# A decoder layer on one core: expert products woven into the next batch's first attention, the whole scan beside the second attention, weights split in a run of their own, fp32 products in attention

## The chip, the cores and the metric

The kernel runs on one core of a Trainium2 (trn2) chip. The metric is the device time of one execution in microseconds (us); lower is better. A core has five engines with queues of their own that meet only at semaphores: TensorE (PE, matrix products), VectorE (DVE), ScalarE (ACT), GpSimd (POOL) and SyncE (SP, which here only issues DMAs).

## What is computed

Three blocks, each added to x, for 4 batches of 512 rows of 512 numbers, all in fp32:

```python
x = x + _L0_attn_ref(_layernorm(x, axis=-1), ...)        # 32 heads of 16, 8 key groups, no mask
x = x + _L0_xattn_ref(ctx_1024, _layernorm(x, axis=-1), ...)
x = x + _L0_ffn_ref(_layernorm(x, axis=-1), ...)
```

The second block is a selective scan over ctx_1024, gated by x:

```python
x = jnp.einsum('ed,bld->bel', in_proj_w, hidden_states)
u = jax.nn.silu(xc + conv_b[None, :, None])              # xc: causal convolution of x, 4 taps
delta = jax.nn.softplus(jnp.einsum('er,brl->bel', dt_proj_w, dt_lo) + dt_proj_b[None, :, None])
dA = jnp.exp(d_t[..., None] * A)                         # 512 channels, 16 states, 512 steps in time
state = state * dA + (d_t * u_t)[..., None] * B_t[:, None, :]
y_t = jnp.einsum('ben,bn->be', state, C_t)
```

The third is a causal attention with rope (16 heads of 128) and a layer of four experts, of which each row takes two. The kernel computes all four experts for all rows and weights them:

```python
a = _attention(_layernorm(hidden_states, ln1_w, ln1_b), wq, bq, wk, bk, wv, bv, wo, bo)
h = hidden_states + a
hmid = jax.nn.gelu(jnp.einsum('td,edi->tei', x, we1) + be1[None], approximate=False)
eout = jnp.einsum('tei,eid->ted', hmid, we2) + be2[None]
out = jnp.einsum('te,ted->td', comb, eout)
```

## The kernel before

`build` writes each engine's queue by hand; `run` writes one batch and is called for each. The scan depends on ctx_1024 alone, so batch b+1's scan runs inside batch b: first a run with the scan of batch 0 alone, then batch 0 (with `split=True`), then a hardware loop over batches 1 and 2, then batch 3 without a scan. Between the runs stand two barriers with a clearing of all semaphores by POOL (`fresh`).

Products are split: each fp32 operand becomes a bf16 high part (ACT rounds) and a bf16 low part (DVE or POOL subtracts), and `pe3` (lines 355 to 357) adds three bf16 products, high x high, high x low, low x high. The second attention's and the experts' weights are 24 chunks of 128 x 2048. Batch 0 splits them (`chunk_hi`, line 937, ACT; `chunk_lo`, line 1165, POOL), spread over the steps of its second attention and its experts, and stores the pairs to `pair_d`; batches 1 to 3 load them.

A batch goes through:

1. *First attention.* Projections, split in three parts and stacked through DRAM (`stk_d`). Then a loop of passes j: in each of the first 32, four row products (`score_rows`, line 606), whose maxima DVE takes (line 1426); from j = 10 on, 32 times, four column products (`score_cols`, line 618), exponentials on ACT (line 977) and the sums over keys (`key_sums`, line 631, four fp32 products on quarters of the array). DVE normalises each group.
2. *Tail.* Output projection, the next batch's scan inputs (`in_project`, convolution, `x_project`, `dt_project`), the gate on the scan's sum `ys`, and the normalised features `ht` of the third block.
3. *Second attention*, 19 steps, one head a step, pipelined: step s projects q and k of head s (`project`, 24 products, plus V of four heads, 48 products, when s is a multiple of 4), takes scores of head s-1, transposes probabilities of head s-2 (`turn`, line 752) and multiplies head s-3 by V (`values`). In steps 7, 11, 15 and 18 four heads go through the output weights (48 products). DVE applies rope (lines 1542, 1547), takes row maxima (1568) and subtracts low parts of the transposed probabilities out of PSUM (1559) and of V (1532); ACT takes exponentials (1121), scales (1069) and rounds (1093, 1101); POOL adds rope's halves (1237) and subtracts rope's low parts (1247) and the output's (1252).
4. *Router and experts.* A top-2 choice on DVE, then per expert 48 products in (`expert_in`) and 48 out (`expert_out`).

The scan is 32 units (16 states, two halves of the channels). Each takes two decays on ACT (line 1044), an input product on POOL (1225), the scan on DVE (1508), the product with C, which lies in PSUM, on DVE (1516), and the sum into `ys` on POOL (1210). The table `SCAN_BESIDE` puts 24 units into the steps of the second attention (two in a step with V or output products, else one) and two beside each expert.

PE writes first-attention rows, q, k, V, transposed probabilities and output rows to a ring of two PSUM banks (`bank_a`), and waits for whoever empties them; in a step, the next head's projection waits until DVE has subtracted the last transposed probabilities of this one.

## Time and profile before

| | |
|---|---|
| time, median of 3 runs (lowest to highest) | 2989.47 us (2987.04 to 2999.89) |
| the profiled execution: time, span | 2993.32 us, 2991.5 us |
| busy: PE, DVE, ACT, POOL | 75%, 66%, 47%, 44% |
| mean granted PE clock, share of full speed | 0.868 |
| DMA | 205 MB, 69 GB/s on average |

A profile is one execution. "Busy" is the time in which an engine had an instruction under way. A row of the timeline has the start (us from the span's start), the duration (us), engine and line, the operation, what it writes and reads, and in square brackets how long the engine stood idle before it and what released it. PE's granted clock has two levels, 1.2 and 2.4 GHz; 1.00 is 2.4 GHz, 0.84 a mix.

### The profile page before, as it was taken

What the parts mean: (1) busy time and instruction counts of PE and PEld (TensorE: products, weight loads), DVE (VectorE), ACT (ScalarE), POOL (GpSimd) and SP (SyncE); (2) the same over time, 40 slices, a digit from 0 to 9 for tenths busy, and PEclk for the clock granted to TensorE, in tenths of its full rate; (3) what the DMA queues carried; (4) which work ended last, traced back from release to release, by engine and by line L of the source; (5) the groups of instructions that cost most, each with busy time, mean ns of one, the idle gap of its engine ahead of it and who ended that gap; (6) DMA issues with size and microseconds to landing.
All of it is one profiled execution on the core that took longest, in us unless ns stands there. A gap on an engine that the chain in (4) does not pass through costs nothing. (4 is left out here: it accounts for less than half of the span.)

```text
span 2991.5 us, 30438 instructions
## 1 busy us (share of the span) xinstructions
PE 2248.3 (75%) x10301; PEld 1001.1 (33%) x10448; DVE 1960.1 (66%) x2852; ACT 1396.6 (47%) x2456; POOL 1305.9 (44%) x720
## 2 busy tenths in 40 slices
PE   2457866677686696788769688678778778589979
PEld 0112223333342222344444222344434312244444
DVE  3886778877566586777756486777755476465531
ACT  3423664555553166445536145555554326254432
POOL 0572026676666101666647200467656500143321
PEclk9796978899888698899979779899988969799979
DMA  2225032322232501222212501122212221112111
GB/s 84 57 78 112 12 79 72 133 72 105 99 113 99 153 12 16 64 66 76 78 36 78 156 17 15 43 64 78 71 50 85 102 59 15 30 53 71 57 43 43
DMA packets 64462, 205.10 MB, mean 69 GB/s; under 512 B 9696, under 2 KB 25568, under 8 KB 47664
## 3 DMA queue, kind: packets, MB, share of 16 engines
q1 hardware_dynamic: 45872, 169.53, 18.4%
q10 hardware_dynamic: 18432, 33.56, 4.2%
q8 instruction: 87, 1.43, 0.2%
q14 instruction: 71, 0.58, 0.1%
HBM read 160.99 MB, written 37.49 MB: 66 GB/s over the span
## 5 line engine op out<-in xcount | busy, mean ns | idle before, releaser
L1426 DVE TENSOR_REDUCE nm<-PS 128x1 f32<-128x512 f32 x512 | 329.4, 682 | 92.5 <-PE PS L606 82.9
L1225 POOL TENSOR_TENSOR region<-region 128x1024 f32<-128x1024 f32 x128 | 343.4, 2689 | 97.4 <-DMA region<-xd_d 77.8
L977 ACT ACTIVATE region<-PS 128x1024 f32<-128x1024 f32 x256 | 250.7, 1022 | 275.9 <-PE PS L618 275.6
L355 PE MATMUL PS<-ht,pair 128*128 128x512 bf16 x756 | 299.6, 396 | 87.2 <-DVE region L1559 67.0
L356 PE MATMUL PS<-ht,pair 128*128 128x512 bf16 x764 | 303.7, 397 | 8.9 <-DVE region L1559 6.8
L357 PE MATMUL PS<-ht,pair 128*128 128x512 bf16 x760 | 300.9, 396 | 0.2
L1508 DVE TENSOR_TENSOR_SCAN region<-region 128x1024 f32<-128x1024 f32 x96 | 276.2, 2877 | 11.0 <-POOL region L1225 10.6
L1247 POOL TENSOR_TENSOR region<-region 128x512 bf16<-128x512 f32 x128 | 164.5, 1305 | 243.7 <-ACT region L1101 243.7
L606 PE MATMUL PS<-region 96*128 96x512 bf16 x384 | 185.3, 503 | 84.6 <-DMA region<-stk_d 51.7
L1210 POOL TENSOR_TENSOR ys<-ys,region 128x1024 f32<-128x1024 f32 x96 | 235.9, 2459 | 7.0 <-DVE region L1516 7.0
L752 PE MATMUL PS<-identf,region 128*128 128x128 f32 x640 | 115.9, 313 | 162.2 <-ACT region L1069 147.9
L1093 ACT ACTIVATE region<-PS 128x512 bf16<-128x512 f32 (+3 forms) x256 | 101.6, 437 | 287.6 <-PE PS L752 287.5
L1237 POOL TENSOR_TENSOR region<-region 128x512 f32<-128x512 f32 x96 | 131.2, 1371 | 202.0 <-DVE region L1547 201.8
L1198 POOL TENSOR_TENSOR region<-region 128x512 bf16<-128x512 f32 x32 | 38.4, 1199 | 394.3 <-ACT region L966 394.3
L1559 DVE TENSOR_TENSOR region<-PS,region 128x512 bf16<-128x512 f32 (+3 forms) x256 | 115.5, 485 | 136.9 <-ACT region L1093 120.4
L356 PE MATMUL PS<-pair,region 128*128 128x512 bf16 x496 | 192.8, 389 | 7.7 <-POOL pair L1165 7.0
L355 PE MATMUL PS<-pair,region 128*128 128x512 bf16 x504 | 196.0, 389 | 3.0 <-POOL pair L1165 2.2
L1547 DVE SCALAR_TENSOR_TENSOR region<-PS,par,ropet 64x512 f32<-64x512 f32 x256 | 191.9, 750 | 8.3
L357 PE MATMUL PS<-pair,region 128*128 128x512 bf16 x504 | 195.6, 388 | 0.8
L1069 ACT ACTIVATE region<-region,rc 128x128 f32<-128x128 f32 (+3 forms) x256 | 122.6, 550 | 126.2 <-DVE rc L1524 126.2
L356 PE MATMUL PS<-region 128*128 128x512 bf16 (+3 forms) x512 | 169.0, 330 | 10.3 <-ACT region L1107 5.4
L357 PE MATMUL PS<-region 128*128 128x512 bf16 (+3 forms) x512 | 164.8, 328 | 0.0
(202 smaller groups left out, 4867.6 us busy)
## 6 DMA issues: line engine op xcount, KB each, us to landing
pair<-pair_d SPq DMA_DIRECT2D x72, 1024.0 KB, 4.9
region<-xd_d ACTq DMA_DIRECT2D x128, 256.0 KB, 3.9
pair<-chunks SPq DMA_DIRECT2D x24, 1024.0 KB, 7.2
pair_d<-pair SPq DMA_DIRECT2D x24, 1024.0 KB, 4.8
region<-stk_d SPq DMA_DIRECT2D x96, 128.0 KB, 5.9
stk_d<-region SPq DMA_DIRECT2D x20, 384.0 KB, 7.0
xt<-x SPq DMA_DIRECT2D x4, 1024.0 KB, 6.8
region<-region SPq DMA_DIRECT2D x32, 128.0 KB, 4.0
```

Of the source, the lines that this page charges most:

```text
L355: nc.tensor.matmul(dst, l(0), r(0), start=start, stop=False)
L356: nc.tensor.matmul(dst, l(0), r(1), start=False, stop=False)
L357: return nc.tensor.matmul(dst, l(1), r(0), start=False, stop=stop)
L606: nc.tensor.matmul(dst, qstack(c)[0:KM, h, P * t:P * (t + 1)], kst[0:KM, (HPC * c + h) // R1], start=True, stop=True).then_inc(*A.one())
L977: nc.scalar.activation(pt1[:, kt % 2, 2 * r2:2 * r2 + 2], src, ACT.Exp, scale=SCALE1).then_inc(*Bf.one())
L1210: nc.gpsimd.tensor_tensor(y, y, bx_at(i), ALU.add).then_inc(s_["y_acc"], 1)
L1225: nc.gpsimd.tensor_tensor(bx_at(i), du[:, NE * u:NE * (u + 1)], bb[:, s % 2].unsqueeze(1).to_broadcast([P, NE, S]), ALU.mult).then_inc(s_[ ...
L1237: nc.gpsimd.tensor_tensor(halves(rp[:, w]), halves(rp[:, w]), rother[w], ALU.add).then_inc(s_["rope_f"], 1)
L1247: nc.gpsimd.tensor_tensor(qr[:, s % 2, w, 1], rp[:, w], qr[:, s % 2, w, 0], ALU.subtract).then_inc(s_["rope_lo"], 1)
L1426: nc.vector.tensor_reduce(nm1[:, c % 2, i:i + 1], src, AX.X, ALU.max, negate=True).then_inc(*Af.one())
L1508: nc.vector.tensor_tensor_scan(flat, da_at(k).rearrange("p e n -> p (e n)"), flat, 0.0, ALU.mult, ALU.add).then_inc(*own.one())
L1547: nc.vector.scalar_tensor_tensor(rother[w][a:a + half], halves(src)[z:z + half], bias[z:z + half], halves(ropet[:, 1])[z:z + half], ALU.ad ...
```

## The change

The diff replaces most of `run`. In words:

- *Order of the runs.* The scan of batch 0 alone as before; then a run with batch 0's first attention alone, the scan inputs of batch 1, and the splitting of the weights; then for each batch b a run, written out four times, that begins with the second attention of b and ends with the experts of b and, for b < 3, the first attention and tail of b+1. So the barrier now stands between the tail and the second attention. The x that the third block starts from goes through DRAM (`x2_d`).
- *Weights.* All 24 chunks are split in the run of the first attention of batch 0, three before the loop and one in every second pass; ACT issues the loads (ring of four) and the stores (`NPAIR` = 2: a chunk waits until the store of the one two before it has landed). POOL subtracts.
- *Scan.* All 32 units lie in steps 0 to 17 of the second attention: two a step, one in steps 7, 8, 11 and 12.
- *Second attention.* q and k after rope, V and the transposed probabilities stay fp32, and scores and values are single fp32 products instead of three bf16 ones. ACT's rounding after rope, POOL's and DVE's subtractions of rope, V and probabilities go. POOL adds rope's halves as before. V and the transposed probabilities (three groups a head: `TURNS`) go to one bank, 6, emptied by ACT (`bank_w`). V and output products are laid between q and k.
- *Experts.* The first expert's input comes before the loop of the first attention. The rest of the units up to the third expert's output are cut in quarters of three products and laid between the row and column products by the table `PARTS` (quarters per pass); their sums go to one bank, 7 (`bank_m`). The last expert's output lies in the tail. Gelu runs on a whole expert at once. The last batch runs router and experts much as before, over five banks.

```diff
-NRAW, NPAIR = 2, 3
-NRING = NRAW + NPAIR
+NRAW, NPAIR = 4, 2
+NRING = 4
...
+TURNS = ((0,), (1, 3), (2,))
...
+def expert_units(kind, e):
+    return [(kind, e, i) for i in range(KC)]
+MOE_EARLY = expert_units("in", 0)
+MOE_LOOP = [_u for _e in range(NEXP - 1)
+            for _p in zip(expert_units("in", _e + 1), expert_units("out", _e)) for _u in _p]
+MOE_TAIL = expert_units("in", 0) + [_u for _e in range(NEXP - 1) for _u in expert_units("in", _e + 1)
+                                    + expert_units("out", _e)] + expert_units("out", NEXP - 1)
+PARTS = [3] * 10 + [2] + [0] * 2 + [2] * 15 + [1] * 2 + [0] * 3 + [3] * 8 + [4] * 2
+QUARTERS = {0: (), 1: (2,), 2: (1, 3), 3: (0, 1, 2), 4: (0, 1, 2, 3)}
+_slots = [(_j, _q) for _j, _n in enumerate(PARTS) for _q in QUARTERS[_n]]
+MOE_SLOT = {_s: (MOE_LOOP[_p // KC], _p % KC) for _p, _s in enumerate(_slots)}
+MOE_AT = {_s: _u for _s, (_u, _k) in MOE_SLOT.items() if _k == KC - 1}
...
-    _k = 2 if _s >= STEPS or len(ring_a_units(_s)) > T + 2 else 1
-    _k = min(_k, NUNIT - _n - (2 * NEXP if _s < STEPS else 0))
+ONE_UNIT = (7, 8, 11, 12)
+SCAN_BESIDE, _n = [], 0
+for _s in range(STEPS - 1):
+    _k = 1 if _s in ONE_UNIT else 2
...
-        vp, at = carve(at, [2, 2, T, D], BF16)
-        qr, at = carve(at, [2, 2, 2, S], BF16)
+        vp, at = carve(at, [2, T, D])
+        qr, at = carve(at, [2, 2, S])
...
-        pt, at = carve(at, [2, T, S], BF16)
+        pt, at = carve(at, [PT_COLS])
...
-                        pe.wait_ge(s_["p_norm"], h + 1)
-                        dst = bank_a()
-                        for t in range(kt, T):
-                            last = nc.tensor.transpose(dst[:, P * t:P * (t + 1)],
-                                                       pf[:, t, P * kt:P * (kt + 1)], identf[:])
+                    def bank_w():
+                        if W.n:
+                            pe.wait_ge(s_["w_free"], W.n)
+                        return PS[:, 6]
...
+                        pe.wait_ge(s_["p_norm"], h + 1)
+                        dst = bank_w()
+                        at = 0
+                        for kt in TURNS[i]:
+                            for t in range(kt, T):
+                                last = nc.tensor.transpose(dst[:, at:at + P], pf[:, t, P * kt:P * (kt + 1)], identf[:])
+                                at += P
+                        last.then_inc(*W.one())
...
-                                pe3(dst, lambda q: qr[:, h % 2, 0, q, P * t:P * (t + 1)],
-                                    lambda q: qr[:, h % 2, 1, q, 0:P * (t + 1)], True, False)
+                                nc.tensor.matmul(dst, qr[:, h % 2, 0, P * t:P * (t + 1)],
+                                                 qr[:, h % 2, 1, 0:P * (t + 1)], start=True, stop=False)
...
-                            last = pe3(PS[:, 7, P * kt:S],
-                                       lambda q: vp[:, g % 2, q, kt, P * hh:P * (hh + 1)],
-                                       lambda q: pt[:, q, kt, P * kt:S], kt == 0, kt == T - 1)
-                        last.then_inc(s_["o_full"], 1)
+                        pe.wait_ge(s_["w_free"], W_AT["v", g, T - 1] + 1)
+                        for i, kts in enumerate(TURNS):
+                            pe.wait_ge(s_["w_free"], W_AT["turn", h, i] + 1)
+                            for kt in kts:
+                                at = PT_AT[kt]
+                                last = nc.tensor.matmul(PS[:, 7, P * kt:S], vp[:, g % 2, kt, P * hh:P * (hh + 1)],
+                                                        pt[:, at + P * kt:at + S], start=kt == 0,
...
+                        before = M.n - len(m_banks)
+                        if M.n == 0:
+                            pe.wait_ge(s_["o_free_head"], H2)
+                            pe.wait_ge(s_["b_free"], 2 * H2)
+                        if before >= 0:
+                            kind, e, i = m_order[before]
+                            pe.wait_ge(s_["g_free" if kind == "in" else "y_free"], KC * e + i + 1)
+                        return m_bank_at(m_order[M.n])
...
+                    def expert(u, parts=range(KC)):
+                        if 0 in parts:
+                            bank_m()
+                            expert_there(u)
+                        for k in parts:
+                            last = expert_part(u, m_bank_at(u), k)
+                        if KC - 1 in parts:
+                            last.then_inc(*M.one())
...
+                            turn_maxima = j % JC == 0 and 0 < j <= JC * QC
+                            for q in range(4):
+                                if rows and not turn_maxima:
+                                    score_rows(rows.pop(0))
+                                if 0 <= n < NCOLS:
+                                    score_cols(n, q // 2, q % 2)
+                                if attend and (j, q) in MOE_SLOT:
+                                    u, k = MOE_SLOT[j, q]
+                                    expert(u, (k,))
...
+                                if q == 2 and 0 <= n - 1 < NCOLS:
+                                    key_sums(n - 1)
...
+                    def chunk_hi(n):
+                        act.wait_ge(s_[f"raw_in{n % NRAW}"], 16 * (n // NRAW + 1))
+                        if n >= NPAIR:
+                            act.wait_ge(s_[f"pair_out{n % NPAIR}"], 16 * (n // NPAIR))
+                        nc.scalar.activation(pair[:, n % NPAIR, 0], raw_at(n), ACT.Copy).then_inc(s_["ch_hi"], 1)
+                        if n:
+                            pair_out(n - 1)
+                            if n - 1 + NRAW < NCH:
+                                raw_in(n - 1 + NRAW)
...
+                    if attend:
+                        dve.wait_ge(s_["y_out"], 16 * T)
...
-        run(0, main=False, ssm=0)
-        fresh()
-        run(0, main=True, ssm=1, split=True)
-        fresh()
-        with nc.Fori(1, B - 1) as b:
-            run(b, main=True, ssm=b + 1)
-            fresh()
-        run(B - 1, main=True, ssm=None)
+        run(None, False, None, 0, alone=True)
+        fresh()
+        run(None, False, 0, 1)
+        for b in range(B):
+            fresh()
+            run(b, b + 1 < B, b + 1 if b + 1 < B else None, b + 2 if b + 2 < B else None)
```

What the tables do to the queues, in three places. First POOL in a plain step of the second attention of a middle batch (1210, 1407: sum into ys; 1225, 1420: unit's input; 1237, 1460: rope; 1247: rope's low parts; 1252, 1465: output's low part). Before:

```order
L1210 TENSOR_TENSOR ys<-ys,region 128x1024
L1225 TENSOR_TENSOR region<-region 128x1024
L1237 TENSOR_TENSOR region<-region 128x512 x2
L1247 TENSOR_TENSOR region<-region 128x512 x2
L1252 TENSOR_TENSOR region<-region 128x512
```

and now:

```order
L1407 TENSOR_TENSOR ys<-ys,region 128x1024
L1420 TENSOR_TENSOR region<-region 128x1024
L1407 TENSOR_TENSOR ys<-ys,region 128x1024
L1420 TENSOR_TENSOR region<-region 128x1024
L1460 TENSOR_TENSOR region<-region 128x512 x2
L1465 TENSOR_TENSOR region<-region 128x512
```

The step has one more unit, that is two operations, and lacks the two subtractions of rope.

DVE in such a step (1508, 1614: scan; 1516, 1622: product with C; 1542, 1547, 1639, 1644: rope; 1559: low parts of probabilities; 1568, 1654: row maxima). Before:

```order
L1524 RECIPROCAL rc<-sm 128x4
L1542 SCALAR_TENSOR_TENSOR region<-PS,par,ropet 128x512
L1547 SCALAR_TENSOR_TENSOR region<-PS,par,ropet 64x2x256 x2
L1559 TENSOR_TENSOR region<-PS,region 128x512
L1508 SCALAR_TENSOR_TENSOR region<-region 128x1024
L1516 TENSOR_TENSOR region<-region,PS 128x1024
L1559 TENSOR_TENSOR region<-PS,region 128x384
L1559 TENSOR_TENSOR region<-PS,region 128x256
L1559 TENSOR_TENSOR region<-PS,region 128x128
L1568 TENSOR_REDUCE nmx<-PS 128x1 x4
```

and now:

```order
L1630 RECIPROCAL rc<-sm 128x4
L1639 SCALAR_TENSOR_TENSOR region<-PS,par,ropet 128x512
L1644 SCALAR_TENSOR_TENSOR region<-PS,par,ropet 64x512 x2
L1639 SCALAR_TENSOR_TENSOR region<-PS,par,ropet 128x512
L1644 SCALAR_TENSOR_TENSOR region<-PS,par,ropet 64x2x256 x2
L1614 SCALAR_TENSOR_TENSOR region<-region 128x1024
L1622 TENSOR_TENSOR region<-region,PS 128x1024
L1654 TENSOR_REDUCE nmx<-PS 128x1 x4
L1614 SCALAR_TENSOR_TENSOR region<-region 128x1024
L1622 TENSOR_TENSOR region<-region,PS 128x1024
```

The subtractions from PSUM are gone, and a second scan stands behind the row maxima.

PE in the loop of the first attention, in a pass with rows, columns and sums (606, 937: rows; 618, 948: columns; 631, 964: sums; 369 to 371: an expert's products). Before:

```order
L606 MATMUL PS<-region 128x512 x3
L618 MATMUL PS<-region 128x512 x2
L606 MATMUL PS<-region 128x512
L618 MATMUL PS<-region 128x512 x2
L606 MATMUL PS<-region 128x512
L631 MATMUL PS<-region 32x512 x4
L606 MATMUL PS<-region 128x512 x2
```

and now:

```order
L937 MATMUL PS<-region 128x512
L948 MATMUL PS<-region 128x512
L937 MATMUL PS<-region 128x512
L948 MATMUL PS<-region 128x512
L369 MATMUL PS<-ht,pair 128x512
L370 MATMUL PS<-ht,pair 128x512
L371 MATMUL PS<-ht,pair 128x512
L937 MATMUL PS<-region 128x512
L948 MATMUL PS<-region 128x512
L964 MATMUL PS<-region 32x512 x4
L937 MATMUL PS<-region 128x512
L948 MATMUL PS<-region 128x512
```

One of the pass's two quarters, three expert products, stands in these rows; the columns are no longer in pairs.

## Rows read from the trace of the kernel before

**Rows 1.** Busy time of each engine by stretch (middle batch; last row: last second attention).
```profile
core 0: us, PE busy (x) PEld busy (x) DVE busy (x) ACT busy (x) POOL busy (x), PEclk, DMA share, GB/s
977.60:1677.80 700.20, 549.30 (x2543) 245.14 (x2580) 473.44 (x704) 339.42 (x611) 331.51 (x190) 0.87 0.21 63
1010.30:1143.30 133.00, 118.70 (x516) 27.36 (x518) 100.90 (x178) 67.19 (x72) 9.66 (x8) 0.84 0.14 25
1143.30:1198.80 55.50, 32.50 (x119) 15.52 (x121) 43.44 (x82) 34.77 (x49) 6.74 (x6) 0.80 0.15 21
1198.80:1551.90 353.10, 275.87 (x1351) 140.64 (x1374) 251.29 (x332) 176.19 (x400) 224.49 (x130) 0.90 0.20 65
1587.00:1677.80 90.80, 77.50 (x344) 35.41 (x348) 54.22 (x53) 36.20 (x52) 64.17 (x30) 0.93 0.16 55
2592.70:2880.20 287.50, 253.15 (x1351) 134.16 (x1374) 153.62 (x276) 136.52 (x337) 99.26 (x84) 0.96 0.16 56
```

**Rows 2.** Starts of batches (POOL's memset), stores at an end, last second attention.
```profile
L1184 POOL MEMSET region<- x4: 524/524/524, 219.0 to 2374.0; 128x512 f32 x4
...
966.93 7.32 SPq L550 DMA_DIRECT2D out<-hid  x4
...
2592.69 0.63 PE L356 MATMUL PS<-pair,ht 128*128 128x512 bf16 x1 [4.84 <-DVE ht L1350]
```

**Rows 3.** Scan, C product, unit's input and sum, rope, output part: ns min/median/max.
```profile
L1508 DVE TENSOR_TENSOR_SCAN region<-region x24: 2279/2320/4232, 1221.4 to 1532.0; 128x1024 f32<-128x1024 f32 x24
...
L1516 DVE TENSOR_TENSOR region<-region,PS x24: 1220/1221/1222, 1223.7 to 1534.3; 128x1024 f32<-128x1024 f32 x24
...
L1225 POOL TENSOR_TENSOR region<-region x24: 2347/2357/4160, 1206.7 to 1528.5; 128x1024 f32<-128x1024 f32 x24
...
L1210 POOL TENSOR_TENSOR ys<-ys,region x22: 2334/2347/4332, 1236.2 to 1524.0; 128x1024 f32<-128x1024 f32 x22
...
L1237 POOL TENSOR_TENSOR region<-region x32: 1257/1266/3246, 1218.9 to 1492.5; 128x512 f32<-128x512 f32 x32
...
L1252 POOL TENSOR_TENSOR region<-region x16: 1143/1154/1159, 1261.5 to 1539.6; 128x512 bf16<-128x512 f32 x16
```

**Rows 4.** Timeline, a scan that meets POOL: start us, us, engine, line.
```profile
1330.62 4.23 DVE L1508 TENSOR_TENSOR_SCAN region<-region 128x1024 f32<-128x1024 f32 x1
...
1332.84 4.16 POOL L1225 TENSOR_TENSOR region<-region 128x1024 f32<-128x1024 f32 x1
```

**Rows 5.** Timeline, first inverse sums of a four-step cycle and its next, twice.
```profile
1326.43 0.18 DVE L1524 RECIPROCAL rc<-sm 128x4 f32<-128x4 f32 x1
...
1408.79 0.18 DVE L1524 RECIPROCAL rc<-sm 128x4 f32<-128x4 f32 x1
...
2694.10 0.18 DVE L1524 RECIPROCAL rc<-sm 128x4 f32<-128x4 f32 x1
...
2759.98 0.18 DVE L1524 RECIPROCAL rc<-sm 128x4 f32<-128x4 f32 x1
```

**Rows 6.** Timeline: bf16 products, then weight loads of an fp32 product's pieces.
```profile
2709.65 0.38 PE L355 MATMUL PS<-pair,ht 128*128 128x512 bf16 x1
2709.86 0.38 PE L356 MATMUL PS<-pair,ht 128*128 128x512 bf16 x1
...
150.07 0.19 PEld L718 LDWEIGHTS PS<-region,identf 128*128 128x128 f32 x1 [0.24 <-issue]
...
150.50 0.19 PEld L718 LDWEIGHTS PS<-region,identf 128*128 128x128 f32 x1 [0.24 <-issue]
```

**Rows 7.** Page, part 5: row maxima, rope; second attention's maxima.
```profile
L1426 DVE TENSOR_REDUCE nm<-PS 128x1 f32<-128x512 f32 x512 | 329.4, 682 | 92.5 <-PE PS L606 82.9
...
L1547 DVE SCALAR_TENSOR_TENSOR region<-PS,par,ropet 64x512 f32<-64x512 f32 x256 | 191.9, 750 | 8.3
...
L1568 DVE TENSOR_REDUCE nmx<-PS 128x1 f32<-128x128 f32 (+3 forms) x256 | 107.2, 481 | 0.0
```

**Rows 8.** Stores of split chunks: issue to landing.
```profile
DMA to landing us min/median/max: 3.9/4.8/10.2
```

1872 lines of the change are left out of this document (1003 added, 869 removed).

## Prediction

> **What bounds the kernel now.** I read the busy shares first: TensorE (PE) 75%, VectorE (DVE) 66% (the table above), so no engine fills the span and the average decides nothing. The second view is the table by stretches [rows 1]. A middle batch lasts 700.2 us: 33 us from its start to the first score row, 133.0 us of first-attention loop, 55.5 us of tail (output, scan inputs, gate, features), 353.1 us of second attention, and 125.7 us of router and experts (1551.9 to 1677.6). The reader should see two different limits. In the loop PE is busy 118.7 us at a granted clock of 0.84, but nearly a third of that is half-speed work that costs nothing, since DVE sets the pace with 128 row maxima of 0.682 us a batch, 87 us, and 24 us of normalising [rows 7]. In the experts (1587 to 1677.8) PE is busy 77.5 us and DVE only 54. So expert products would fit beside the loop. The third view is the end and start of batches [rows 2]: the last output store, the barrier and the next batch's start.
>
> The fourth view is the scan. Undisturbed it takes 2.28 us, the two POOL operations of a unit 2.35 us each [rows 3]. When they meet, they don't share: a scan of 4.23 us is 2.28 us plus a wait of 1.95 us for the running POOL operation, and the POOL operation that began under it takes 4.16 us [rows 4]. Row maxima, rope and the product with C (1.22 us, C in PSUM) show no such stretching. The fifth view is the period of the second attention. Four steps (one with V products, one with output products, two plain, six scan units in all) take 82.4 us with scans and 65.9 us in the last batch, without them [rows 5].
>
> **The change, part by part.** Time before for this sum is the profiled span, 2991.5 us; around it the execution took 2993.3 us, and the median of the runs shown is 2989.5 us, so the profile is 0.1% above it.
>
> *Constants and the lone scan* stay: 219.0 us [rows 2].
>
> *Second attention beside a scan.* Removed per head: four DVE subtractions of the turned probabilities (1.8 us), two ACT roundings and two POOL subtractions after rope (2 x 1.15 us), and per V group four DVE subtractions. Added: an fp32 product in place of three bf16 ones. Bf16 products of 512 columns start 0.215 us apart; two fp32 products of 512 columns, in four pieces, start 0.43 us a piece, so 0.86 us a product against 0.65 us [rows 6]. Scores and values are 1280 columns each a head: 2.15 us each instead of 1.62, 17 us more PE a batch. PE per plain step is 24 projections x 0.215 = 5.2, values 2.15, scores with mask 2.35, ten transposes at 0.11 = 1.1: 10.8 us. A V or output block adds 48 x 0.215 = 10.3 us. Moved: the scan's 32 units now all lie here (24 before, 8 beside the experts), two in most steps and one in steps 7, 8, 11 and 12.
>
> A plain step with two units has on DVE 0.2 + rope 6 x 0.75 + maxima 1.7 [rows 7] + 2 x 3.5 = 13.4 us, and on POOL 4 x 2.35 + 2 x 1.26 + 1.15 = 13.1 us. Since scans exclude POOL operations, the pair needs 13.1 + 2 x 2.28 = 17.65 us. That is longer than PE's 10.8 and is what ends last there. In a V or output step PE needs 21.1 us plus about 1 us for each wait for the single bank that now takes V and the turned probabilities. About 5 us of it can run ahead into the slower plain step, but the next piece of V must wait for ACT, which waits for DVE. I put these steps at 20 us, and a cycle of four at 75.3. By step: 17 + 17 (steps 0, 1) + 35.3 (2, 3) + 21 (4) + 35.3 (5, 6) + 75.3 + 75.3 (7 to 14) + 21 (15) + 31 (16, 17: 2 x 14 with their ends) + 18 (18) = 346, and 2.5% for waits, 355 us. The bounds: the no-scan stage (2592.7 to 2880.2, 288 us [rows 1]) with 17 us of dearer products and two scan-only steps of 10 us, 325 us; every unit with the wait that it has now (rival B), 432 us. I take 355, as the port sum is the nearest thing to a row. So the stage, relieved of some 77 us of DVE and POOL work and loaded with 66 us of moved scan, gains nothing.
>
> Rule against this part: the Trainium skill, "SBUF — State Buffer", section "Who interferes with whom", says that a VectorE instruction with two SBUF inputs contends with a GpSimd instruction that reads SBUF, and that the later one blocks fully. By that rule the port sum is a floor. Without it, as two independent queues, the plain step would be 13.4 us and the stage about 300 us. The trace agrees with the rule (4.23 and 4.16 us [rows 4]).
>
> *Head, to the first score row.* Before: router and features until the experts, then after the experts and a barrier, 33 us of projections, splitting and stacking [rows 1, 2]. Now PE does projections of 12 to 24 products at 0.215 us [rows 6] (3 x 2.6 + 5.2), features 3.4, router 7, two projections 5.2 and the first expert's input, 48 x 0.215 = 10.4: 39 us; the DMAs of the stacks and DVE's router chain lie beside that. I put 40 us. At nothing I cost the reload of the next x and of the old x (x2): these transfers are issued a whole second attention earlier, and stores of this size land in about 5 us [rows 8].
>
> *Woven loop.* To 128 row products, 128 column products and 32 groups of key sums (0.22, 0.22, 0.86 us: 83 us) come 96 quarters of three products, 62 us, and 5 us of bias rows. The table of quarters gives, as the larger of PE and DVE per pass: 10 x 2.8; 3 passes 9.7; 15 x 3.88 (PE); 5 x 3.4 (DVE); 8 x 3.66; 2 x 4.3: 151, with the bias rows 156 us. The loop now runs 7% above such a sum (124 against 133); that and half-speed stretches make 172 us. Bounds: 156 at full clock; 197 if each of 24 units waits about 1 us for its eviction from the only expert bank. DVE gets 12 evictions of 0.75 us, ACT 12 of 0.69 us and two Gelus, which lie beside PE work. If PE's cover went, DVE's 124 us would be next.
>
> On the clock, the row shows a mean of 0.84 in the loop, with PE waiting for DVE [rows 1]. The Trainium skill, "TensorE: Matmul & The Clock Gate", section "What's actually happening", says that the throttled state is the default and activity releases it. By the rule, denser work gives 156 us and the sum would end some 48 us lower; at the row's 0.84, PE's 150 us of work would be 179 us. I stay between.
>
> *Tail.* 55.5 us as now; plus the last expert's output (10.4 us of PE, of which about 9 delay the gate), plus work that used to run beside the second attention and now precedes the barrier (second half of delta, four initial outputs, the bias adds on POOL), 8.7 us; plus the barrier with nothing left to drain, 3.6 us: from the end of the output stores (974.2) to POOL's first work (977.6) [rows 1, 2]. Together 77 us, and 65 us in the batch that prepares no scan. Behind the added wait of DVE for the output stores stand the next hidden rows; the stores are issued 15 us earlier, so I cost it at nothing.
>
> *First run.* The first attention of batch 0 stands alone: 33 + loop + 55.5 + 12.3 us. Beside its loop 21 weight chunks are split, one in every second pass. "Once" saves nothing: now, too, each of the 24 chunks is stored once [rows 8]. ACT rounds (1.9 us), issues, and waits until the store of two chunks before has landed (4.8 us, under load more). That is near 9 us a chunk, 185 us; bounds 133 (hidden) and 271 (10.2 us landings, the slowest now seen [rows 8]). So 286 us.
>
> *Last batch.* Its second attention, router and experts now take 2991.5 - 2592.7 = 398.8 us [rows 1, 2]; +17 for fp32, -15 for bank waits gone: 401.
>
> **Sum.** 219 + 286 + 2 x (355 + 40 + 172 + 77) + (355 + 40 + 172 + 65) + 401 = 2826 us of span, and 2 around it: 2828 us, 5.5% less. The gain is experts inside the loop (about 55 us a batch); it is not in the second attention.
>
> **Rivals.**
> A: The second attention follows PE, since PE no longer waits for DVE's subtractions. For it: in the trace DVE's subtractions of the turned probabilities end many of PE's waits there, and without scans the stage takes 288 us [rows 1]. Against: 17.65 us of port. Cycle 70 instead of 78, stage 325: 2828 - 90 = 2738 us.
> B, slower: the exclusion costs more than its sum. Now four steps take 82.4 us for a port sum of 65.8; the 16.6 us over it are 2.8 us for each of six units. If each unit of the 14 two-unit steps keeps that wait on top of 17.65 us, a stage has 77 us more and the whole 2828 + 231 = 3059 us. It decides from 4.0 us a two-unit step (168 / 42). Against: part of the 16.6 us is PE's V block waiting, not the port.
> C: Experts are not hidden in the loop (one bank, half clock): 197 us, 2828 + 75 = 2903 us.
> D: The splitting is bound by stores: 271 us, 2828 + 86 = 2914 us. That is also the case where "all split once early" does not do what it says, as it only moves the price.
>
> **Numbers.** Chances: forecast 0.47, A 0.20, B 0.09, C 0.16, D 0.08. The forecast's own spread is +-50 us (stage 355 +- 12, loop 172 +- 5). The range leaves out B and the far half of A's own spread: 2700 to 2935 us. About 0.5% (15 us) is what a measurement can tell from no change. Slower 0.08 (nearly all of B), same 0.04 (B weaker, or C and D together), faster 0.88.
>
> **What would show it.** Right: expert products between score rows, in a loop of 165 to 180 us; plain steps of 17 to 19 us with scans of 3 to 4 us; stage 340 to 370; first loop near 185 us with ACT waiting for stores. Wrong: plain steps of 13 or of 22 us, PE idle before expert units, or a barrier gap above 10 us.

## The result, and the profile after

The changed kernel takes 2950.97 us (median of 4 runs, 2943.7 to 2957.7), the kernel before 2988.26 us on the same chip: the ratio is 0.9867, 95% interval 0.9847 to 0.9887. So it is faster by 1.3%, where 5.5% was forecast; 2951 us lies above the range, which ended at 2935 us. The profiled execution's span is 2952.7 us at a mean granted clock of 0.884 (before: 0.868).

A joined run is one that ends a batch b and begins b+1; there are three. Its head is what lies between the end of the second attention and the first score row, its woven loop the loop with expert products. The first view is again the table of stretches, of the run that ends batch 1 and begins batch 2 (whole, second attention, head, woven loop, tail with barrier), then the last second attention, without a scan. It answers to [rows 1].

```profile
core 0: us, PE busy (x) PEld busy (x) DVE busy (x) ACT busy (x) POOL busy (x), PEclk, DMA share, GB/s
1180.00:1869.50 689.50, 545.36 (x2409) 246.33 (x2453) 444.69 (x624) 328.31 (x567) 317.19 (x157) 0.89 0.23 67
1180.00:1540.40 360.40, 288.58 (x1249) 147.47 (x1272) 256.44 (x281) 173.17 (x378) 258.46 (x112) 0.91 0.23 74
1540.40:1588.70 48.30, 37.38 (x195) 21.66 (x196) 18.07 (x56) 16.00 (x27) 10.36 (x7) 0.82 0.70 134
1588.70:1789.80 201.10, 174.53 (x803) 55.83 (x817) 112.99 (x192) 97.23 (x106) 30.99 (x26) 0.93 0.11 36
1789.80:1869.50 79.70, 44.88 (x168) 21.37 (x170) 57.19 (x95) 41.91 (x56) 17.38 (x12) 0.76 0.23 67
2547.90:2840.40 292.50, 266.21 (x1225) 138.42 (x1246) 116.29 (x197) 118.83 (x289) 58.81 (x48) 0.98 0.17 59
```

Set beside the forecast's sum, in us:

| part | forecast | measured in the three joined runs | difference, sum of three |
|---|---|---|---|
| second attention beside a scan | 355 | 359.7, 360.4, 360.5 | +16 |
| head | 40 | 48.2, 48.3, 48.3 | +25 |
| woven loop | 172 | 201.1, 201.1, 201.3 | +87 |
| tail (77, 77, 65) | 219 | 79.7, 79.7, 68.4 | +9 |
| lone scan, first run, last batch | 219 + 286 + 401 | 219.8 + 271.5 + 404.8 | -10 |

The differences add up to 127 us, which is the measured span (2952.7) less the forecast one (2826). Two thirds of it lie in the loop, a fifth in the head before it.

In the loop, TensorE is busy for 174.5 of 201.1 us; it is the engine that fills the stretch, and DVE (113 us) no longer paces it. The second view, the waits of that stretch, names what its matmuls and weight loads waited for; a row has the total, the number of times and the longest.

```profile
PEld PS L937 <- DVE nm L1890: 30.8, 47, 1.3
...
PEld PS L948 <- ACT region L1329: 13.1, 7, 6.4
...
PEld PS L369 <- ACT region L1170: 10.5, 12, 1.6
PE PS L948 <- ACT region L1329: 10.4, 3, 5.9
...
PEld PS L369 <- DVE hid L1725: 7.5, 8, 1.2
...
PE PS L369 <- ACT region L1170: 4.6, 8, 1.1
...
PE PS L369 <- DVE hid L1725: 3.0, 4, 0.9
...
PE PS L370 <- DVE hid L1725: 0.9, 1, 0.9
```

L1170 and L1725 are the evictions of the only expert bank. A wait stands in both kinds of row, for the weight load (PEld) and for its product (PE), so the two are not to be added: products stood still for 4.6 us behind ACT and 3.0 + 0.9 us behind DVE, 8.5 us, and their weight loads for 10.5 + 7.5 = 18 us, in which the usual distance between two loads is counted too. L1329 are the exponentials of the column products. Two of the waits for them are long, and the timeline of ACT shows why (start, duration, and in brackets the idle time and its releaser):

```profile
1639.70 1.02 ACT L1329 ACTIVATE region<-PS 128x1024 f32<-128x1024 f32 x1 [0.50 <-PE PS L948]
1640.75 1.28 ACT L1175 ACT_TABLE_LOAD   x1
1642.04 1.91 ACT L1175 ACTIVATE region<-region 128x2048 f32<-128x2048 f32 x1
1643.98 2.19 ACT L1187 ACTIVATE region<-region 128x512 bf16<-128x512 f32 x4
1646.19 1.28 ACT L1329 ACT_TABLE_LOAD   x1
1647.48 1.94 ACT L1329 ACTIVATE region<-PS 128x1024 f32<-128x1024 f32 x2
```

```profile
1648.56 0.61 PE L948 MATMUL PS<-region 99*128 99x512 bf16 x1 [4.37 <-ACT region L1329]
```

The Gelu of a whole expert takes ACT 6.7 us here: a table load of 1.28 us, the Gelu 1.91, four roundings 2.19, a table load back 1.28. Behind it stand exponentials, and TensorE waits 4.37 us for them; after the next Gelu it waits 5.9 us.

The last view is DVE's and POOL's timeline in two plain steps of the second attention beside a scan, 15.2 and 14.7 us from one inverse of sums to the next. They answer to [rows 4, 5].

```profile
1353.23 0.18 DVE L1630 RECIPROCAL rc<-sm 128x4 f32<-128x4 f32 x1 [2.93 <-ACT region L1257]
1353.37 0.75 DVE L1639 SCALAR_TENSOR_TENSOR region<-PS,par,ropet 128x512 f32<-128x512 f32 x1
1354.15 1.53 DVE L1644 SCALAR_TENSOR_TENSOR region<-PS,par,ropet 64x512 f32<-64x512 f32 x2
1355.95 0.75 DVE L1639 SCALAR_TENSOR_TENSOR region<-PS,par,ropet 128x512 f32<-128x512 f32 x1 [0.28 <-PE PS L371]
1356.74 1.53 DVE L1644 SCALAR_TENSOR_TENSOR region<-PS,par,ropet 64x512 f32<-64x512 f32 x2
1358.30 2.29 DVE L1614 TENSOR_TENSOR_SCAN region<-region 128x1024 f32<-128x1024 f32 x1
1360.63 1.22 DVE L1622 TENSOR_TENSOR region<-region,PS 128x1024 f32<-128x1024 f32 x1
1361.77 1.68 DVE L1654 TENSOR_REDUCE nmx<-PS 128x1 f32<-128x128 f32 x4
1363.36 3.88 DVE L1614 TENSOR_TENSOR_SCAN region<-region 128x1024 f32<-128x1024 f32 x1
1367.28 1.22 DVE L1622 TENSOR_TENSOR region<-region,PS 128x1024 f32<-128x1024 f32 x1
1368.41 0.17 DVE L1630 RECIPROCAL rc<-sm 128x4 f32<-128x4 f32 x1
...
1379.14 2.78 DVE L1614 TENSOR_TENSOR_SCAN region<-region 128x1024 f32<-128x1024 f32 x1
1381.95 1.22 DVE L1622 TENSOR_TENSOR region<-region,PS 128x1024 f32<-128x1024 f32 x1
1383.09 0.17 DVE L1630 RECIPROCAL rc<-sm 128x4 f32<-128x4 f32 x1
```

```profile
1358.40 3.27 POOL L1460 TENSOR_TENSOR region<-region 128x512 f32<-128x512 f32 x1 [1.32 <-DVE region L1644]
1361.62 1.16 POOL L1465 TENSOR_TENSOR region<-region 128x512 bf16<-128x512 f32 x1
1362.74 2.36 POOL L1407 TENSOR_TENSOR ys<-ys,region 128x1024 f32<-128x1024 f32 x1
1365.24 4.16 POOL L1420 TENSOR_TENSOR region<-region 128x1024 f32<-128x1024 f32 x1
1369.37 2.35 POOL L1407 TENSOR_TENSOR ys<-ys,region 128x1024 f32<-128x1024 f32 x1
```

From 1353 to 1383 us DVE stands idle 0.3 us: each of its rows begins where the former ends. Its queue is what sets these steps. The second scan (1363.36) begins under POOL's sum (1362.74) and takes 3.88 us, and POOL's input product (1365.24) begins under that scan and takes 4.16 us: both are stretched, as the forecast had it. But POOL's second unit of the step ends in the next step: it lags.

### The profile page after: what moved, and what is told of

It reads as the page before. It is cut to its first block and busy times, and to the rows that moved or that the text cites. A ratio compares the mean times of both kernels' runs of the same rounds, so it can differ in the third digit from the quotient of the medians.

```text
span 2952.7 us, 28285 instructions
## 1 busy us (share of the span) xinstructions
PE 2269.2 (77%) x9770; PEld 1008.9 (34%) x9936; DVE 1766.4 (60%) x2500; ACT 1346.6 (46%) x2276; POOL 1257.1 (43%) x648
## 5 line engine op out<-in xcount | busy, mean ns | idle before, releaser
L1420 POOL TENSOR_TENSOR region<-region 128x1024 f32<-128x1024 f32 x128 | 358.5, 2808 | 120.8 <-DMA region<-xd_d 107.9
L1460 POOL TENSOR_TENSOR region<-region 128x512 f32<-128x512 f32 x128 | 238.9, 1874 | 283.3 <-DVE region L1644 283.3
L1329 ACT ACTIVATE region<-PS 128x1024 f32<-128x1024 f32 x256 | 257.8, 1023 | 191.9 <-PE PS L948 189.6
L369 PE MATMUL PS<-ht,pair 128*128 128x512 bf16 x708 | 280.0, 395 | 46.2 <-ACT region L1170 23.4
L370 PE MATMUL PS<-ht,pair 128*128 128x512 bf16 x763 | 300.8, 394 | 6.8 <-DVE hid L1725 2.8
L371 PE MATMUL PS<-ht,pair 128*128 128x512 bf16 x761 | 298.5, 392 | 0.3
L948 PE MATMUL PS<-region 99*128 99x512 bf16 x512 | 197.9, 407 | 61.4 <-ACT region L1329 56.2
L937 PE MATMUL PS<-region 96*128 96x512 bf16 x512 | 213.2, 422 | 39.0 <-DVE nm L1890 23.9
L740 PE MATMUL PS<-identf,region 128*128 128x128 f32 x640 | 113.5, 295 | 151.0 <-ACT region L1247 78.7
L1639 DVE SCALAR_TENSOR_TENSOR region<-PS,par,ropet 128x512 f32<-128x512 f32 x128 | 95.1, 743 | 169.8 <-PE PS L371 169.1
L1428 POOL TENSOR_TENSOR region<-region 128x512 bf16<-128x512 f32 x32 | 37.8, 1182 | 355.0 <-ACT region L1310 355.0
L752 PE MATMUL PS<-region 128*128 128x128 f32 (+3 forms) x512 | 179.7, 474 | 0.0
L1435 POOL TENSOR_TENSOR region<-region 128x512 bf16<-128x512 f32 x64 | 74.7, 1189 | 238.6 <-ACT region L1187 238.5
L1654 DVE TENSOR_REDUCE nmx<-PS 128x1 f32<-128x128 f32 (+3 forms) x256 | 110.6, 484 | 108.3 <-PE PS L754 108.2
L1247 ACT ACTIVATE region<-PS 128x512 f32<-128x512 f32 (+1 forms) x192 | 100.1, 521 | 157.1 <-PE PS L740 157.1
```

What stands on the lines that cost most here:

```text
L369: nc.tensor.matmul(dst, l(0), r(0), start=start, stop=False)
L370: nc.tensor.matmul(dst, l(0), r(1), start=False, stop=False)
L371: return nc.tensor.matmul(dst, l(1), r(0), start=False, stop=stop)
L752: nc.tensor.matmul(dst, qr[:, h % 2, 0, P * t:P * (t + 1)], qr[:, h % 2, 1, 0:P * (t + 1)], start=True, stop=False)
L937: nc.tensor.matmul(dst, qstack(c)[0:KM, h, P * t:P * (t + 1)], kst[0:KM, (HPC * c + h) // R1], start=True, stop=True).then_inc(*A.one())
L948: last = nc.tensor.matmul(dst[:, r], kst[0:KM + 3, g, P * kt:P * (kt + 1)], qstack(c)[0:KM + 3, R1 * g + 2 * r2 + r - HPC * c], start=True ...
```

## The experiments

"The changed kernel" is the kernel after. All are compared with the kernel before on the same chip; figures in brackets behind a ratio are its 95% interval. Each stands beside the changed kernel's 0.9867. Times of stages, heads and loops are read from one trace a kernel.

**More banks for expert units.** The map from unit to bank, and the waits that go with it:

```diff
+                if n < KC + 2 * KC:
+                    return (7, 6)[n % 2]
+                if n >= KC + 4 * KC:
+                    return (0, 1, 7)[n % 3]
+                return 7
...
-                return PS[:, m_banks[m_pos[u] % len(m_banks)]]
+                return PS[:, m_no(m_pos[u])]
```

> The changed kernel with more than one bank for the expert units of a joined run: bank 6 and 7 in turn for the first twelve, banks 0, 1 and 7 for the last eight, which lie after the last row product; the eight in between keep bank 7 alone. Theory 1, bank waits: in the changed kernel's loop TensorE's weight loads wait 27 us for the eviction of the only expert bank (16 us ACT, 11 us DVE), and about 3 us more in the head. 20 of 27 waits go, so a loop falls from 201 to 183 to 188 us and the whole by 45 to 60 us, to about 2895 us. Theory 2, the clock and the products themselves are what fill the loop: the waits only move to the next row or column product, the loop stays above 196 us and the whole above 2935 us.

Measured: 2918.57 us, 0.9785 [0.9754, 0.9816]. The head fell from 48.3 to 41.1 us, more than the first theory's 3 us. The loop fell only to 196.2 us, which is the second's number. In part the first theory asked for too much: its 27 us are those of the weight loads and of the products added, where the products had stood still for 8.5 us. The rest has a reason that neither names. DVE's timeline in the second pass of that loop shows a new wait, in the bias products' place:

```profile
1574.76 1.29 DVE L1734 TENSOR_TENSOR hid<-PS,hid 128x512 f32<-128x512 f32 x2 [8.22 <-POOL hid L1499]
```

```profile
1566.69 1.95 PE L866 MATMUL PS<-region 4*128 4x512 f32 x4 [0.94 <-DVE region L1730]
1575.51 3.77 PE L866 MATMUL PS<-region 4*128 4x512 f32 x4 [6.87 <-DVE hid L1734]
```

```profile
1575.00:1585.00 10.00, 9.49 (x23) 3.23 (x24) 5.59 (x9) 0.69 (x1) 9.06 (x8) 0.63 0.05 20
```

L1499 is POOL's addition of the old x, which comes back from DRAM tile by tile through one buffer. The loads of the last three tiles also stand in SyncE's queue behind the transfers of the stacks. In the changed kernel SyncE issues the first of them at 1576.58 us, 22 us after POOL has added the first tile (1554.2 us):

```profile
1576.58 14.55 SPq L576 DMA_DIRECT2D region<-x_d  x3
```

There the head was long enough to cover most of that. Here it was not: TensorE stood still for 6.9 us. Its granted clock over the following 10 us was 0.63, but that is not the stop's doing alone: over the 10 us from 1595 in the changed kernel, at the same bias products and without such a stop, it was 0.51.

**The old x in one load.** It goes into the place of the experts' hidden rows, free until the first Gelu:

```diff
-        x2s, _ = carve(at, [D])
+        x2s, _ = carve(at_hm, [T, D])
...
-                        sp.dma_start(x2s, x2_d[0]).then_inc(s_["x2_in"], 16)
+                        sp.dma_start(x2s, x2_d.rearrange("t p d -> p t d")).then_inc(s_["x2_in"], 16)
```

> The changed kernel with the four tiles of the old x loaded at once at the start of a joined run (into the place of the experts' hidden rows) instead of tile by tile, each behind the addition of the one before. In the changed kernel POOL waits 5.4 us for these loads within the loop, and the bias products stand there from 1592 to 1600 us at half clock. Theory 1: the chain of four loads is just hidden as long as the head is 48 us: within 6 us of the changed kernel (2945 to 2951 us). Theory 2: it already holds the bias products and with them the first passes: 3 x 4 to 7 us less, 2925 to 2938 us.

Measured: 2950.1 us, 0.9902 [0.9882, 0.9921], the first two loops 201.1 and 203.2 us. Alone it gives nothing, as theory 1 has it. Then both edits:

> Both edits, more banks for expert units and the old x loaded at once. With the banks alone (2918.6 us) DVE stood 8.2 us in each loop's second pass for POOL's addition of the old x, TensorE 6.9 us, and the clock fell to 0.63 after it. Theory 1, a second wait took over what the banks gave: the loop falls from 196 to 184 to 188 us, the whole by another 25 to 35 us, to 2885 to 2893 us. Theory 2, the wait only shows time that the next passes absorb: no less than 2908 us.

Measured: 2891.32 us, 0.9688 [0.9667, 0.9708]; head 41.2 us, loop 189.4 us. The loop is 12 us shorter than in the changed kernel (the expectation asked for 13 to 17) and 7 us shorter than with the banks alone, the whole 27 us shorter than with the banks alone (25 to 35 expected). So of the first edit's gain the reload had taken away more than half in the loop. The loop's 11.7 us are more than the 8.5 us in which products stood still for the bank; the clock has risen from 0.93 to 0.95.

**Gelu.** First its tables only, with a copy in place of the Gelu, which leaves the Gelu of batches 0 to 2 out:

> The changed kernel with a copy in place of the whole-expert Gelu in the three joined runs (this leaves the Gelu of batches 0 to 2 out), so that ACT loads no function table for it and back. Theory 1, ACT blocked by Gelu: each of three Gelus in a run costs ACT 1.3 us of table load, 1.9 us, 2.2 us of rounding and 1.3 us of table load back, and behind them wait exponentials (one column product waits 6.3 us) and expert evictions: without the loads a loop is 6 to 10 us shorter, the whole 18 to 30 us, about 2927 us. Theory 2, ACT is ahead again before PE notices: within 6 us, above 2943 us.

Measured: 2934.83 us, 0.9827 [0.9798, 0.9855]; loop 195.6 us, 5.5 us shorter. That is near theory 1 (6 to 10 us), less than its lower end. The whole's interval touches that of the changed kernel (0.9847 to 0.9887), so the gain rests on the traces: there the three joined runs are 7.9, 7.5 and 7.0 us shorter, and the first run, which has no Gelu, is 10 us longer. Then the Gelu moved, on top of the run with both edits:

```diff
-            for _p in zip(expert_units("in", _e + 1), expert_units("out", _e)) for _u in _p]
+            for _u in expert_units("in", _e + 1) + expert_units("out", _e)]
...
-GELU_AT = {10: 1, 29: 2}
+GELU_AT = {6: 1, 24: 2}
+HI_AT = {10: 1, 29: 2}
```

> Both edits of the run before and the units in another order: each expert's four inputs ahead of the former's four outputs, so that the Gelu of expert 1 runs in pass 6, where ACT has no exponentials, and that of expert 2 in pass 24, where TensorE drains for the maxima; rounding stays in passes 10 and 29. Theory 1, ACT's Gelus hold column products (in passes 11, 12 and about 30 the sums of keys start 8.4, 4.9 and 10 us apart instead of 4.2): 6 to 9 us less a loop, 18 to 27 us of the whole against the run with both edits, near 2868 us. Theory 2: it moves the stall to pass 24: within 6 us of the run with both edits.

Measured: 2855.75 us, 0.9578 [0.9562, 0.9594]. The loop fell by 12.1 us, more than the 6 to 9 expected, the whole by 36 us. The edit moves the Gelus and reorders the units at once, so the 12.1 us are those of both. The stretches of its head and loop:

```profile
1506.10:1547.30 41.20, 34.62 (x195) 21.15 (x197) 19.13 (x56) 15.88 (x27) 13.67 (x9) 0.88 0.73 144
1547.30:1724.60 177.30, 166.82 (x803) 55.08 (x817) 112.40 (x192) 94.30 (x104) 28.51 (x24) 0.98 0.13 39
```

With TensorE busy for 166.8 of 177.3 us the granted clock is 0.98, where it was 0.93 in the changed kernel and 0.84 in the loop before. A pass with three quarters (nine expert products), four column products and the sums now takes 3.92 us, where the forecast's table has 3.66: the eight pieces of a sum take 1.00 us to the next product and the product before them 0.31 instead of 0.22. In the two passes that turn maxima beside columns (16 and 24) TensorE takes 2.2 to 2.4 us more, and the bias products 7.0 us for the 5 in the sum. 32 x 0.26 + 2 x 2.3 + 2 = 15 us: with the table's 156 that is 171 of 177 us.

**The router's exponentials behind the first evictions**, on ACT, in the changed kernel and then in the best version:

```diff
                         if between:
                             for u in MOE_EARLY:
                                 expert_in(u)
+                            router_exps()
```

> The changed kernel with the router's two exponentials on ACT behind the first expert's four evictions instead of ahead of them. Theory 1: the head's 5.7 us in which TensorE waits for the first eviction go, since ACT stood waiting for the router's chain on DVE; the chain then ends 2 to 8 us later, hidden: 3 x 4 to 6 us, about 2936 us. Theory 2: the chain's end then delays the bias products in pass 1 by as much, and the whole stays within 6 us of 2951 us.

> The best version so far (2855.8 us: more banks, the old x at once, Gelu moved) and the router's exponentials behind the first expert's evictions on ACT. By itself the last edit gave nothing (2948.7 against 2951): the head was 7.4 us shorter (40.9) and the loop 4 to 7 us longer, as the bias products then waited for the old x's tiles. With these loaded at once the gain should stay, but two banks have already taken most of that wait (TensorE waits 1.1 and 1.8 us in that place now): 3 x 1 to 3 us less, 2847 to 2853 us. Rival: the router's chain ends later and the bias products wait for it: 2856 us or more.

Measured: 2948.66 us, 0.9877 [0.9847, 0.9907], no difference to the changed kernel: the head is 40.9 us, 7.4 shorter, and the loop 205 to 209 us. On the best version so far, 2881.32 us, 0.9649 [0.9633, 0.9665], which is 21 us (by the ratios) to 26 us slower than without it (2855.75) and against the expectation. The waits around the start of its loop show the price: DVE stands for the first exponential, with the loop's first row maxima in its queue behind the router's chain.

```profile
DVE gv L1711 <- ACT gt L1316: 8.4, 1, 8.4
```

Head and loop together are 39.2 + 187.0 us instead of 41.2 + 177.3. The 7.4 us that the router costs the first evictions are there, but they can't be had by letting the router wait.

**No weave.** All experts ahead of the loop in five banks, Gelu by unit:

```diff
-                        if not between:
-                            comb_bias()
-                            for u in MOE_TAIL[KC:]:
-                                expert(u)
+                        comb_bias()
+                        for u in MOE_TAIL[KC:]:
+                            expert(u)
...
-                                if attend and (j, q) in MOE_SLOT:
-                                    u, k = MOE_SLOT[j, q]
-                                    expert(u, (k,))
```

> The changed kernel with all experts ahead of the loop of the first attention in the joined runs (in five banks, Gelu by unit, as in the last batch), and all else as it is. The prediction's step, experts hidden beside the loop for about 55 us a batch: the loop falls from 201 to 133 us, but experts take 90 us in the open and more with Gelu tables; a run is some 45 us longer than the forecast 644 us. Against the run as measured (689 us) it would be the same: head 35, experts 90, loop 133, tail 70, attention 360, 688 us. So the theory that weaving in this form gives almost nothing expects 2951 within 30 us. The rival, that weaving does give its 45 to 55 us a run and something else of the run cost more, expects 3085 to 3115 us.

Measured: 3014.09 us, 1.0095 [1.0069, 1.0121], 68 us above the changed kernel (the ratios' difference, 0.0228, of 2985 us); by the traces the three joined runs are 18, 15 and 23 us longer. Neither number was met; it is nearer to the first. Head with experts takes 139.7 us and the loop 141.9 (together 281.6), where the changed kernel has 48.3 + 201.1 and 14.7 us more of tail (79.7 instead of 65). The loop alone, without experts, is 142 us, not the 133 of [rows 1].

**Products in the second attention.** First both fp32 products undone:

```diff
-                                nc.tensor.matmul(dst, qr[:, h % 2, 0, P * t:P * (t + 1)],
-                                                 qr[:, h % 2, 1, 0:P * (t + 1)], start=True, stop=False)
+                                pe3(dst, lambda q: qr[:, h % 2, 0, q, P * t:P * (t + 1)],
+                                    lambda q: qr[:, h % 2, 1, q, 0:P * (t + 1)], True, False)
...
+                            nc.vector.tensor_tensor(pt[:, 1, at:at + n], PS[:, 6, 0:n], pt[:, 0, at:at + n],
+                                                    ALU.subtract).then_inc(s_["w_free"], 1)
```

> The changed kernel with the fp32 products of the second attention undone: three bf16 products for scores and values, ACT's rounding and POOL's subtraction of the low parts after rope, DVE's subtraction of the low parts of V and of the turned probabilities. Per stage: PE -17 us, DVE +16 x 1.8 + 16 x 0.7 = +40 us, POOL +32 x 1.15 = +37 us, ACT +32 x 0.6 = +19 us. Theory 1, the stage beside a scan is set by DVE and POOL: it is 30 to 50 us longer (360 to 390 to 410 us), the last stage without a scan 0 to 15 us longer, so the whole 3040 to 3100 us. Theory 2, it follows PE (rival A's premise): the stage within 10 us of 360 us, the whole within 30 us of 2950 us.

Measured: 3207.09 us, 1.0756 [1.0738, 1.0774]. A stage takes 434.8 us instead of 360.4, the last one, without a scan, 315.1 instead of 292.5. It is more than theory 1 asked for, and theory 2 is out. The waits of that stage show where most of it passes: before the transposes of probabilities (L740) TensorE waits for DVE to empty the one bank they go to.

```profile
PE PS L740 <- DVE region L1666: 90.6, 29, 8.4
```

In the changed kernel, where ACT empties it, that wait is 22.4 us a stage; in the kernel before, with two banks in turn and DVE's subtractions, it was 23.4 us. How much of the 74 us is DVE's work and how much the single bank, no run separates. Then only the scores' part of it:

> The changed kernel with only the products of scores undone (three bf16 products, ACT's rounding and POOL's subtraction after rope); V and the turned probabilities stay fp32. The run that undid both had stages of 435 us instead of 360 and 22 us more without a scan. Theory 1, plain steps follow DVE's queue: DVE gets nothing here, so the stage grows by less than 15 us, the whole by under 45 us (2951 to 2996 at most), and the other 60 us a stage came from DVE's subtractions and the single bank that waits for them. Rival, the chain POOL adds, ACT rounds, POOL subtracts, before the scores and before the next rope decides: 30 us or more a stage, the whole above 3040 us.

Measured: 3096.93 us, 1.0356 [1.033, 1.0381], stage 406.6 us, 46 us more: the rival, not the theory. Two of its plain steps, by stretches:

```profile
1420.00:1439.30 19.30, 14.63 (x75) 8.05 (x73) 15.71 (x15) 10.67 (x25) 19.01 (x10) 1.00 0.23 82
1439.30:1458.50 19.20, 7.48 (x38) 4.40 (x38) 15.70 (x15) 10.87 (x25) 18.91 (x10) 0.82 0.09 28
```

Here POOL is busy for 19.0 of 19.3 us: four operations of 2.35, two of 1.26 and three of 1.15 are 15.4 us, and with the two scans of 2.28 us that they may not share 19.9 us, 3% above the step. So with the subtractions of rope a plain step is set by POOL and the port, and without them by DVE's queue.

**What paces the steps.** A lighter product on the upper halves of the same words, which leaves the lower halves out (one execution):

```diff
-                                nc.tensor.matmul(dst, qr[:, h % 2, 0, P * t:P * (t + 1)],
+                                nc.tensor.matmul(dst, top(qr[:, h % 2, 0, P * t:P * (t + 1)]),
...
+        def top(a):
+            return a.bitcast(BF16)[:, 1::2]
```

> The changed kernel with the scores' and values' fp32 products replaced by one bf16 product on the upper halves of the same words (this leaves the lower halves of q, k, V and the probabilities out): per stage 2560 columns x 16 heads x 0.645 us per 512 = 52 us less of PE, nothing else on any engine. The V and output steps take 22 to 24 us with and without a scan, so PE paces them: 3.2 us less in each of 8. Plain steps (14.7 to 15.9 us with a scan, 11.95 without): if DVE and POOL pace them, no change: stage 360 to 330 to 338 us, last stage 292 to about 245. If PE paces all steps, the stage falls by the whole 52 us to 308. If the port paces all, it stays above 352 us.

Measured: 2848.51 us, stage 339.5 us, last stage 256.7. Plain steps are as before (15.16 and 14.68 us), V and output steps 21.1 and 19.3 instead of 24.0 and 22.3: the latter follow PE, the former don't. Then POOL's sum cut to 8 of 512 columns, which leaves most of it out (one execution):

```diff
-                        nc.gpsimd.tensor_tensor(y, y, bx_at(i), ALU.add).then_inc(s_["y_acc"], 1)
+                        y = y[:, :, 0:8]
+                        nc.gpsimd.tensor_tensor(y, y, bx_at(i)[:, :, 0:8], ALU.add).then_inc(s_["y_acc"], 1)
```

> The changed kernel with POOL's sum of each unit beside the attention cut to 8 of 512 columns (this leaves most of the sum into ys out): 32 x 2.2 us = 70 us less POOL in a stage, same waits. The forecast's step (POOL and scans share a port, 17.65 us a plain step with two units): plain steps fall by up to 4.5 us to PE's 12 us, and the stage from 360 to 320 to 335 us. Rival, plain steps follow DVE's queue and PE, since POOL may lag a unit and catch up in the longer steps: plain steps 14 to 15.5 us, stage 350 us or more.

Measured: 2928.99 us, stage 352.6 us: the rival. DVE's timeline again, inverses of sums and the scans between them:

```profile
1352.99 0.17 DVE L1631 RECIPROCAL rc<-sm 128x4 f32<-128x4 f32 x1
...
1357.74 2.29 DVE L1615 TENSOR_TENSOR_SCAN region<-region 128x1024 f32<-128x1024 f32 x1
...
1362.80 4.23 DVE L1615 TENSOR_TENSOR_SCAN region<-region 128x1024 f32<-128x1024 f32 x1
...
1368.20 0.17 DVE L1631 RECIPROCAL rc<-sm 128x4 f32<-128x4 f32 x1
```

The step still takes 15.2 us. One of its scans meets POOL's input product and takes 4.23 us, the other takes 2.29; DVE has no gap. The stage's 8 us come from elsewhere, chiefly from steps 4 and 7 (23.9 us each instead of 26.8 and 25.2). Last, the one-unit steps put elsewhere, on top of the best version:

```diff
-    _k = 1 if _s in ONE_UNIT else 2
+    _k = 1 if _s in (9, 10, 13, 14) else 2
```

> The best version (2855.8 us: more banks, the old x at once, Gelu moved) with the four steps of one scan unit changed: 9, 10, 13 and 14, which have no V or output products, instead of 7, 8, 11 and 12, which have. Theory 1, plain steps follow DVE's queue (its records stand back to back in them: 13.4 us of work and 1 to 2 us of stretched scans; 14.7 to 15.2 us) and V and output steps follow PE (22.4 and 24.0 us with a scan and without): four plain steps fall to 12 to 12.6 us, the others stay: a stage is 8 to 11 us shorter, the whole 24 to 33 us, near 2828 us. Rival 1, the port sum of a cycle decides (the forecast's step): a cycle of four steps has the same units, no change, 2850 us or more. Rival 2, V steps grow since ACT's evictions of V wait behind two more decays and DVE's second scan: 2860 us or more.

Measured: 2815.18 us, 0.9417 [0.9397, 0.9438], the fastest version; stage 346.5 us, 10.9 us shorter. The inverses of sums around two of the changed steps:

```profile
1304.11 0.17 DVE L1655 RECIPROCAL rc<-sm 128x4 f32<-128x4 f32 x1
...
1315.61 0.18 DVE L1655 RECIPROCAL rc<-sm 128x4 f32<-128x4 f32 x1 [1.62 <-ACT region L1280]
...
1327.57 0.18 DVE L1655 RECIPROCAL rc<-sm 128x4 f32<-128x4 f32 x1 [1.74 <-ACT region L1280]
...
1350.43 0.17 DVE L1655 RECIPROCAL rc<-sm 128x4 f32<-128x4 f32 x1
```

They take 11.5 and 11.96 us, the step after them 22.9 us with two units, against 22.3 with one. The brackets have changed, too: DVE now waits for ACT. Theory 1 is met; a cycle with the same units is 6 us shorter, so its port sum doesn't set it. The whole gained 40.6 us where three times 10.9 would give 33; by the traces (38.9 us in all) the first of the three joined runs gained 15.3 us and not 11, and the first run, in which nothing was changed, 2.5 us. Both stay unexplained.

## Why the prediction was wrong

1. **The loop (172 forecast, 201.1 measured) is the step that failed.** The text had the elements: that each of 24 units waits about 1 us for its eviction from the only expert bank was in the upper bound, 197 us, and in rival C. I took 156 plus 16 and gave C 0.16. Two terms were left out of the 172, and each measured 12 us. The single bank: 201.1 to 189.4 us with more banks and the old x at once. "Two Gelus, which lie beside PE work" don't: TensorE stood still for 4.4 and 5.9 us behind them, and their place and the order of the units cost 12 us (189.4 to 177.3). The 16 us over 156 were used up by something else: the table's passes were counted with key sums of 0.86 us and no drain for the maxima, 15 us with the bias products. Much of that showed in the loop before, where a group of key sums also takes 1.00 us to the next product, and I had spread it as "7%". Rival C alone gave 2903 us, inside the range; with 4 us more in each loop (12), the heads (25) and the second attention (16) the whole was above it. I had treated the cases as if one came at a time.

2. **The head (40, measured 48.3).** TensorE waited 5.7 us for the first expert's first eviction and twice 0.78 us for the next ones. The eviction stood on ACT behind the router's two exponentials, and these behind DVE's chain. The forecast counted TensorE's work and let "DVE's router chain lie beside that"; it did not ask what ACT has queued behind it. Two banks took the wait away (41.1 us).

3. **The reload of the old x, costed at nothing, was right only as long as its cover lasted.** It cost nothing while the head was 48 us, and 7 us a loop once the head was 41 us. The reason given (issued a whole second attention earlier) holds for the first tile alone; the other three are issued behind the stacks' transfers, and each behind an addition.

4. **The second attention (355, measured 360): the size right, the mechanism not.** Its port sum of 17.65 us a plain step was to be "a floor"; the plain steps with two units take 13.9 to 15.9 us. V and output steps were put at 20 us; in steps 8 to 12 they take 24.0 and 22.3, with a scan as without (24.0 and 22.4 in the last stage), and elsewhere up to 26.8. The two errors cancel: a cycle is 15.2 + 14.7 + 22.3 + 24.0 = 76.2 us against 75.3 forecast. The port is exclusive, as said: the scans' times reach from 2.28 to 4.48 us here, and the Trainium skill, "SBUF — State Buffer", section "Who interferes with whom", states that the later of two such instructions blocks fully; the 3.88 us of the scan that began 0.6 us behind POOL's sum agree. But a rule for a port gives a floor only for a step in which POOL must finish its share. In the changed kernel it may lag into a step where TensorE takes 24 us, so each of the two plain steps shown pays DVE's own 13.4 us and one or two meetings, 1.3 to 1.8 us. In the run with rope's subtractions, where scores wait for POOL, the same sum (19.9 us) is close to the step (19.2 to 19.5).

5. **That the stage "gains nothing" holds only as a sum.** Undoing the fp32 products makes a stage 74 us longer (77 us of relieved work in the forecast), and the stage as changed is 7 us longer than before, so the scan units moved in took it all. But in the run that undoes them TensorE waits 68 us a stage longer for the one bank of the transposed probabilities, so the 74 us are not the products' own alone.

6. **Rival A** (the stage follows PE, 325 us) is half right: V and output steps do. **Rival B** (2.8 us a unit on top of 17.65) did not come: 15.2 us is far below its point of decision, 21.65 us (17.65 + 4.0). **Rival D** did not come either: the first loop took 177.4 us (185 forecast).

7. **The clock.** The forecast stood between 0.84 and full speed. It was 0.84 in the loop before, where TensorE waited for DVE in most passes, 0.93 in the changed loop and 0.98 once most waits were gone. The Trainium skill, "TensorE: Matmul & The Clock Gate", section "What's actually happening", has activity release the throttle; the three rows agree with that order. But the 156 us that went with full clock were not reached even at 0.98 (177 us): the terms of point 1 were missing, not the clock.

The weave itself gives 15 to 23 us a joined run over experts ahead of the loop, where the forecast had about 55 us a batch. With the loop at 177 us instead of 201 it would give some 24 us more, an estimate, as the version without a weave was not run with these edits.

## What to carry to other kernels

When work is woven into a loop so that another engine becomes the bound, count every unit's wait for its buffer and every table load that lands between the units: each is now on the path. Before an edit is costed at nothing, write down the cover and its length; here a shorter head uncovered a reload, and two edits that by the ratios gave 24 us and nothing by themselves gave 53 together. And a sum over a shared port bounds a stretch only if both sides must end in it; look in which steps an engine may lag, and put the extra work where another engine is slow anyway, which was worth some 40 us more.
